# Layer 3 of a four-layer graph network: one-hots turned from the bf16 ranking matrix, three of four gathers weighed on ScalarE

**Trace summary.** The page is one execution under the profiler, slowest core; times in us unless marked ns, Lnnn a source line. Parts: engine busy times, 40 slices in busy tenths (PEclk is TensorE's granted clock), DMA queues, the critical chain, the costliest instruction groups (busy, mean ns, idle before and its releaser), DMA issues. The chain is left out here.

```text
span 6238.5 us, 139405 instructions
## 1 busy us (share of the span) xinstructions
PE 5299.1 (85%) x33332; PEld 3936.7 (63%) x33333; DVE 4969.0 (80%) x18648; ACT 3684.5 (59%) x10368; POOL 4315.1 (69%) x4060
## 2 busy tenths in 40 slices
PE   3887878369999588888888699969999799999995
PEld 1443333146666366666666588867888577777774
DVE  9998888379999488888888544447888699999995
ACT  4766666247666377777777433326666455555553
POOL 2777777668888478888888477767877455555552
PEclk9999999679999799999999799989999899999997
DMA  5400000059988699999999599979999666666662
GB/s 190 176 1 1 1 1 1 7 169 275 271 272 270 174 238 239 242 240 246 241 240 243 146 276 276 276 210 319 329 326 322 178 179 178 183 178 183 178 181 82
DMA packets 700272, 1206.90 MB, mean 193 GB/s; under 512 B 124790, under 2 KB 357590, under 8 KB 700016
## 3 DMA queue, kind: packets, MB, share of 16 engines
q1 hardware_dynamic: 563536, 934.56, 50.7%
q0 software_dynamic: 136480, 269.34, 17.1%
HBM read 784.62 MB, written 418.96 MB: 193 GB/s over the span
## 5 line engine op out<-in xcount | busy, mean ns | idle before, releaser
L984 POOL TENSOR_TENSOR l_rstd<-l_rstd,pow 112x4 f32<-112x4 f32 x336 | 406.4, 1210 | 469.9 <-DVE l_rstd L979 465.1
L995 ACT ACTIVATE l_new<-l_res,l_shift,l_rstd 112x128 f32<-112x128 f32 x1344 | 553.1, 488 | 255.4 <-DVE l_shift L989 253.4
L1018 POOL DMA_INDIRECT l_rows_in<-heads_rows,l_idx_in x448 | 565.2, 1262 | 130.8 <-issue 125.6
L617 POOL DMA_INDIRECT edges_dst<-carry_r,idx x432 | 425.0, 984 | 242.0 <-issue 241.1
L1018 POOL DMA_INDIRECT l_rows_in<-in_x,l_idx_in x448 | 495.0, 1105 | 130.3 <-issue 124.1
L1018 POOL DMA_INDIRECT l_rows_out<-other_rows,l_idx_out x448 | 488.6, 1091 | 136.6 <-issue 121.9
L504 DVE CUSTOM_DVE_ANT_0 junk<-hotw,ps_rank 128x448 f32<-128x448 bf16 x864 | 500.9, 613 | 62.5 <-PE ps_rank L572 61.9
L1018 POOL DMA_INDIRECT l2b_rows_in<-h_rows,l2b_idx_in x448 | 451.2, 1007 | 132.8 <-issue 126.5
L1018 POOL DMA_INDIRECT l_rows_in<-own_rows,l_idx_in x448 | 452.3, 1010 | 128.8 <-issue 114.4
L458 ACT ACTIVATE to_win<-iota_win,past_win 128x448 bf16<-128x448 f16 x810 | 494.0, 654 | 71.3 <-PEq L172 64.4
L1018 POOL DMA_INDIRECT l2a_rows_in<-x_rows,l2a_idx_in x448 | 436.1, 973 | 140.8 <-issue 125.0
(11 more groups left out here) (456 smaller groups left out, 17148.7 us busy)
## 6 DMA issues: line engine op xcount, KB each, us to landing
state_rows<-l_state SPq DMA_DIRECT2D x112, 469.0 KB, 4.4
heads_rows<-l2b_heads SPq DMA_DIRECT2D x112, 455.0 KB
l_late<-late_dst SPq DMA_DIRECT2D x224, 224.0 KB
x_rows<-l_new SPq DMA_DIRECT2D x224, 224.0 KB
own_rows<-l_tab SPq DMA_DIRECT2D x112, 448.0 KB
other_rows<-l_tab SPq DMA_DIRECT2D x112, 448.0 KB
l_other<-other_rows SPq DMA_DIRECT2D x112, 448.0 KB
l_own<-own_rows SPq DMA_DIRECT2D x112, 448.0 KB, 9.3
```

The source lines that it names most:

```text
L617: pool.indirect_dma_start(dram["edges"][k], bass.IndirectOffsetOnAxis(ap=idx[:, r, k:k + 1], axis=0), carry[:, r, k, :], None, bounds_chec ...
L984: pool.tensor_tensor(self.rstd[:, b, :], self.rstd[:, b, :], self.t["pow"][0:W, 0:G], ALU.pow).then_inc(self.rstd_ready, 1)
L995: ins = act.activation(out[:, w, :], r[:, w, :], ACT.Identity, scale=self.rstd[:, b, w:w + 1], bias=self.shift[:, b, w:w + 1])
L1018: pool.indirect_dma_start(self.rows[:, r, w, :], None, self.table, bass.IndirectOffsetOnAxis(ap=self.idx[:, r, w:w + 1], axis=0)).then_inc ...
```

**Timings so far.**

| what | value |
|---|---|
| median of three runs | 6248.3 us (6242.15 to 6248.74) |
| profiled execution, its time | 6240.19 us |
| profiled execution, its span | 6238.5 us |
| busy between 5300 and 5600 us: PE, DVE, ACT, POOL | 300.0, 284.4, 176.5, 176.5 us |
| granted clock in that stretch | 1.00 (2.4 GHz) |
| weighing on DVE, L1825, 512 elements a partition | 684 ns |
| small addition on DVE, L1815, 16 elements | 168 ns |
| one ScalarE multiplication, L1899, 64 elements | 333 ns |
| upper part on ACT, L1885 | 227 ns |
| transpose of the one-hot, L1929, fp32, 128 columns | 277 ns |
| ranking matmul, L1961, bf16, 128 columns | 230 ns |
| ACT's wait a group for `l_slope` (DVE L1774) | 2.67 us |
| ACT's wait a group for `l_ps_mix` (PE L1949) | 1.77 us |

**Computes.**

```python
x = _layernorm(x + _L0_gnn_ref(...)); x = _layernorm(x + _L1_gnn_ref(...)); x = _layernorm(x + _L2_gnn_ref(...))
# layer 3
h = (x @ W).reshape(n, HEADS, HID)                 # HEADS, HID = 4, 64
a_src = jnp.einsum('nhf,hf->nh', h, att_src)
a_dst = jnp.einsum('nhf,hf->nh', h, att_dst)
e = jax.nn.leaky_relu(a_src[src] + a_dst[dst], 0.2)
m = jax.ops.segment_max(e, dst, num_segments=n)
ex = jnp.exp(e - m[dst])
alpha = ex / jax.ops.segment_sum(ex, dst, num_segments=n)[dst]
agg = jax.ops.segment_sum(h[src] * alpha[:, :, None], dst, num_segments=n)
out = jax.nn.relu(agg.reshape(n, HEADS * HID) + bias) @ fc_w + fc_b
x = _layernorm(x + out)
```

**Modification.** The one-hot is turned from `not_hot`, bf16, into a bf16 view of the same PSUM bank, and ScalarE's copy out of PSUM makes the complement again (`scale=-1, bias=1`). So `turn` waits for `masked` in place of `made`. `mask` moves from sixth to second place in ScalarE's list. VectorE weighs window 0 alone, ScalarE windows 1, 2 and 3; ScalarE's semaphore now steps twice a group, after windows 1 and 3.

```diff
+    turned16 = ps_turn[0:W, 0:G * P // 2].bitcast(BF16)
...
             def weigh(i, c):
                 dve.wait_ge(weight, group(i, c) + 1)
-                rows = gather.rows[:, slot(i, c, LONG), 0:2, :].rearrange("p o w r -> p (o w) r")
+                rows = gather.rows[:, slot(i, c, LONG), 0:1, :].rearrange("p o w r -> p (o w) r")
                 dve.tensor_tensor(heads_of(rows[:, :, 0:HF]), heads_of(rows[:, :, 0:HF]),
-                                  rows[:, :, HF:HR].unsqueeze(3).to_broadcast([P, 2, HEADS, HID]), ALU.mult).then_inc(weighed, 1)
+                                  rows[:, :, HF:HR].unsqueeze(3).to_broadcast([P, 1, HEADS, HID]), ALU.mult).then_inc(weighed, 1)
...
-                act.activation(hot_t[:, c % 4, :, :].rearrange("p w e -> p (w e)"), ps_turn[0:W, :], ACT.Copy).then_inc(turned_sb, 1)
+                act.activation(hot_t[:, c % 4, :, :].rearrange("p w e -> p (w e)"), turned16, ACT.Copy, scale=-1.0, bias=1.0).then_inc(turned_sb, 1)
...
             def weigh(i, c):
                 r = c % LONG
                 act.wait_ge(weight, group(i, c) + 1)
-                for w in (2, 3):
+                for w in (1, 2, 3):
                     for k in range(HEADS):
                         part = gather.rows[:, r, w, k * HID:(k + 1) * HID]
                         ins = act.activation(part, part, ACT.Copy, scale=gather.rows[:, r, w, HF + k:HF + k + 1])
-                ins.then_inc(weighed_act, 1)
+                    if w != 2:
+                        ins.then_inc(weighed_act, 1)
...
-            rounds(act, [(0, indices), (3, upper_part), (5, own_exponents), (5, exponents), (6, weigh), (3, mask), (6, keep_ends), (8, relu),
+            rounds(act, [(0, indices), (3, mask), (3, upper_part), (5, own_exponents), (5, exponents), (6, weigh), (6, keep_ends), (8, relu),
                         (11, normalize), (3, copy_turned), (3, copy_split)], 0, z.ng, STRAIGHT)
...
             def turn(i, c):
                 g = group(i, c)
-                pe.wait_ge(made, g + 1)
+                pe.wait_ge(masked, g + 1)
                 wait(pe, turned_sb, g)
                 for w in range(G):
-                    ins = pe.transpose(ps_turn[0:W, w * P:(w + 1) * P], hot[:, c % LONG, w, :], t["ident"][:, :])
+                    ins = pe.transpose(turned16[:, w * P:(w + 1) * P], not_hot[:, c % 2, w, :], ident16[:, :])
                 ins.then_inc(turned, 1)
...
             def add_up(i, c, half):
                 g, r = group(i, c), c % 4
                 if half:
-                    pe.wait_ge(weighed_act, g + 1)
+                    pe.wait_ge(weighed_act, g * 2 + 2)
                 else:
                     pe.wait_ge(weighed, g + 1)
+                    pe.wait_ge(weighed_act, g * 2 + 1)
                     pe.wait_ge(owned, g + 1)
```

**After the run.** New time over old: 1.0059, so slower.

The changed kernel takes 6280.35 us (median of 4 runs, 6278.65 to 6284.62) against 6245.23 us for the kernel before in the same comparison: ratio 1.0059, 95% interval 1.0046 to 1.0073. It is slower by 35 us, outside the range of 6234 to 6263 us. The profiled execution has a span of 6282.7 us.

The account below looks back on a forecast made before the run. The prediction took VectorE to pace the last layer's steady stage: 10.72 - 0.27 + 0.37 = 10.82 us a group against 10.79, +0.03 us over 112 groups, +3 us, giving 6251 us, between 6234 and 6263.

Parts of the forecast that it names:

- wait about 0.37 us for ScalarE's upper part: VectorE's steady step, last layer: it wants the upper part at 5412.89 but starts at 5413.26, behind the mask.
- save 0.27 us on weighing: VectorE's step: weighing one window instead of two, 256 fewer elements, saves about 0.27 us a group.
- TensorE's shorter step buys nothing: Steady stage: VectorE paces at 10.82 us a group, so TensorE's shorter step brings no time.
- the transposes' saving: TensorE's step: four transposes at 230 ns in bf16 instead of 277 ns in fp32, estimated 0.16 to 0.2 us a group.
- the term that the forecast did sum: Steady stage: VectorE's step lengthens by 0.03 us in each of 112 groups, +3 us.
- PE could run at about 10.6 us a group: TensorE's steady step: falls from 10.79 us to about 10.6 us through the cheaper bf16 transposes.
- strongest rival: Upper part comes early enough, both engines keep savings, TensorE's 10.6 us paces, near 6229 us; faster by over 0.2%: 0.22.
- ScalarE has room for four more multiplications: ScalarE's step: four more small multiplications cost about 1 us; it idles 2.67 and 1.77 us a group before two waits.

**Why the prediction was wrong.**

The main cause: turning the one-hot from bf16 makes the granted clock fall to 0.50 (1.2 GHz) for about 3.4 us in one group of four or five on average, 24 times in a stage that had no fall before. The bf16 transposes alone, in an otherwise old kernel, measured ratio 1.0058 (6280.87 us). The whole change without them measured 1.0011, and the whole change with 0.16 us of matmuls that nobody reads ahead of the transposes measured 1.0012, both with no fall in the steady stage. The bf16 transposes take about 0.2 us of work a group from TensorE in a stretch that stays nearly as long as it was (2.94 us against 3.01 us from the first transpose to the first adding-up matmul), and the falls begin right behind that stretch. The layer grew by 34.6 us. The longer step is 0.05 us times 111, 5.6 us, and the rest, 29.0 us over 24 falls, is about 1.2 us for each. TensorE itself loses more by a fall: from turn to turn such a group takes 12.39 us in place of 10.72 us. It makes up a part of that in the groups behind it, because its own step of 10.72 us is shorter than VectorE's 10.84 us.

Point by point:

- The forecast had VectorE wait about 0.37 us for ScalarE's upper part, because the mask now stands ahead of it, and save 0.27 us on weighing, so that the step becomes 10.82 us and the kernel 3 us slower. This mechanism was right, and its size nearly: the operation started 0.35 us later, the weighing took 418 ns in place of 684, and a step without a fall took 10.84 us. With the transposes back in fp32 this part stood alone and measured +6 us (ratio 1.0011, from 1.0001 to 1.0020).
- It said that TensorE's shorter step buys nothing, because VectorE paces. This is the step of the forecast that failed. It counted the transposes' saving as slack without a price. The sum had no term for the clock. The rows of before showed PE at 1.00 all through the stage and busy without a gap, and nothing in them tells how near it was to falling. The price was about 29 us, ten times the term that the forecast did sum.
- It said that PE could run at about 10.6 us a group. Not reached. With the mask put back late, so that VectorE did not wait for the upper part, a step without a fall took 10.72 us. PE then waited about 0.15 us for ScalarE's last copy of the step, which stands behind relu, normalization and another copy. This path from PE through ScalarE and back to the ranking is a second chain nearly as long as PE's own work. The trace of before had it already: ScalarE's last copy (L1891, 0.26 us from 5409.76) ended at 5410.02 us and the ranking's weights loaded at 5410.16. With the mask late they loaded 0.06 us behind the end of that copy, so there was about 0.08 us to win.
- Its strongest rival was that the upper part comes early enough, and the time ends near 6229 us (its own step of 10.6 us gives 6227). With the mask late the upper part did come in time, and the kernel took 6281.68 us (ratio 1.0059), as slow as the change itself: 8 us were won by the step of 10.72 us, and about 40 us lost by 24 falls.
- It said that ScalarE has room for four more multiplications. Right: this alone measured 0.9999 (0.9990 to 1.0009).

The Trainium skill (TensorE: Matmul & The Clock Gate, section "HAM oscillation — how this bites in real kernels") ties falls of the clock to stretches in which TensorE waits for data from a DMA. Here the trace shows no such wait: PE is busy for 6.00 of the 6 us around the fall, and what the distances of its starts show is a wait of 0.14 to 0.21 us a group, for ScalarE or VectorE. The same page (section "Part 4: PE-mode transpose") says that a transpose does not count as PE-busy in the way of a matmul. That is in line with one thing seen here, that ordinary matmuls put beside the transposes kept the clock up; against it, the fp32 transposes, which are transposes as well, kept it at 1.00.

What stays open is why the clock falls: by the shorter time of the bf16 transposes, by their kind, or by the wait that they leave in the stretch. In every kernel of this case with falls in the stage, PE waits 0.14 to 0.21 us a group longer between the turn and the ranking than in the kernel before, and in every one without falls 0.05 us longer at most; so wait and falls always came together. It is not the wait for ScalarE in particular. The changed kernel has 8 of its 24 falls in groups in which the ranking's first weights load 0.89 us behind the first spreading weights, as in the kernel before, and not 1.03 us; in these PE had waited for VectorE ahead of the spreading. No run took the wait away without adding work.

**What to carry to other kernels.**

When a change takes work from TensorE, ask which stretch it thins out, and whether TensorE can close the gap; if another engine's chain keeps the stretch as long as it was, the saving is idle time, and the clock may be what it costs. After such a change read the granted clock in windows of a microsecond and not from the page's digits. Where the clock falls, a little unread work in that very stretch can be worth more than it costs: here it gained 0.47% for 0.16 us a group, and the same work nearly 5 us later in the step gained nothing.

**What the runs showed of the hardware.**

- The granted clock fell to 0.50 for about 3.4 us while PE's records were without a gap. "PE busy 100%" is therefore no sign that the clock is safe; in these records a wait of 0.15 us shows only in the distances of the starts.
- It depended on one stretch of the step: from 5000 to 5975 us the changed kernel has 19 falls, with two small matmuls more in that stretch none, with the same two nearly 5 us later in the step 14.
- A transposition of 128 columns took 272 ns from fp32 and 218 ns from bf16 at full clock; ScalarE's copy of its result out of PSUM took 582 ns from bf16 against 581 ns from fp32, so the narrower type saved ScalarE nothing.
